# Sandwich layer on eight cores: first loads ahead, first tiles kept, and projection copies placed by an estimate of which engine is free

### Which function is being tuned?

```python
x = L0_attn_x                                   # [16, 2048, 1024] f32
# attention: 8 heads of key size 64, value size 128
n = layernorm(x)
q, k = (n @ Mq), (n @ Mk)                       # each [.., 512]
v = n @ Mv                                      # [.., 1024]
# the reshape (B,C,512)->(B,8,C,64) and the later ones are plain reshapes
att = softmax(q k^T / sqrt(64), axis=1)         # axis 1 of [B*H, q, c]: over the queries
x = x + layernorm(att v)
# feed-forward, hidden 3072, int32 weights scaled by 1/127
h = silu(layernorm(x) @ w_gate^T) * (layernorm(x) @ w_up^T)
x = x + layernorm(h @ w_down^T)
```

### Which lines change?

The results of the projections (`evac`) no longer take VectorE and ScalarE in turn: the program keeps an estimate of when each of the two is free (`busy`, from a cost given with each call) and gives the copy to the one that is free first. The x tiles 0 to 3 are loaded into `x1`, where the residual later reads them, so that they are not loaded a second time; the loads of x tiles 4 to 7 are issued together. The first loads of the attention (`load_qk(0)`, `load_qk(1)`, the first half of the first `load_v`) are issued during the projections of block 3 and not after them. The conversions of the gate and up weights are placed at other units, the scaling of the attention's result (`ln2`) is put 3.4 and not 2.2 us later on the virtual clock, and the down weights are loaded in 24 pieces instead of 12, from the second unit pair of the first feed-forward block on.

```diff
--- before.py
+++ after.py
@@ -42,6 +42,7 @@
         self.ops = {e: [] for e in self.ENGINES}
         self.now, self.pending, self.order = 0.0, [], 0
         self.beside = lambda share: None
+        self.busy = {"scalar": 0.0, "vector": 0.0}
         for e in ("tensor", "scalar", "vector", "gpsimd"):
             self.sem("c_" + e)
 
@@ -57,11 +58,16 @@
         self.count[inc] += amt
         return (inc, self.count[inc])
 
-    def act(self, fn, *waits):
-        return self.put("scalar", fn, waits, "c_scalar")
-
-    def dve(self, fn, *waits):
-        return self.put("vector", fn, waits, "c_vector")
+    def act(self, fn, *waits, cost=0.6, lag=0.0):
+        return self.put(self.loaded("scalar", cost, lag), fn, waits, "c_scalar")
+
+    def dve(self, fn, *waits, cost=0.6, lag=0.0):
+        return self.put(self.loaded("vector", cost, lag), fn, waits, "c_vector")
+
+    def loaded(self, eng, cost, lag):
+
+        self.busy[eng] = max(self.busy[eng], self.now + lag) + cost
+        return eng
 
     def pool(self, fn, *waits):
         return self.put("gpsimd", fn, waits, "c_gpsimd")
@@ -145,7 +151,6 @@
     q_w = [P.sem(f"q_w{i}") for i in range(5)]
     q_qks = [P.sem(f"q_qks{i}") for i in range(NBLK)]
     q_vs = [P.sem(f"q_vs{i}") for i in range(4)]
-    q_x1a = [P.sem(f"q_x1a{i}") for i in range(4)]
     q_qk = [P.sem(f"q_qk{i}") for i in range(2)]
     q_v = [P.sem(f"q_v{i}") for i in range(12)]
     q_x1 = [P.sem(f"q_x1{i}") for i in range(8)]
@@ -245,7 +250,7 @@
     def ln_apply(dst, src, mv, rs, s, *waits):
         return P.dve(lambda v: v.tensor_scalar(
             dst[:, :], src[:, :], mv[:, 2 * s:2 * s + 1], rs[:, s:s + 1],
-            AL.subtract, AL.mult), *waits)
+            AL.subtract, AL.mult), *waits, cost=0.85)
 
     def ln_shift(mv, rs, nb, s, ready):
 
@@ -254,30 +259,35 @@
 
     def ln_scale(dst, y, rs, nb, s, *waits):
         return P.act(lambda a: a.activation(dst[:, :], y[:, :], AF.Identity, bias=nb[:, s:s + 1],
-                                            scale=rs[:, s:s + 1]), *waits)
+                                            scale=rs[:, s:s + 1]), *waits, cost=1.3)
 
     def add_tile(xt, y, *waits):
         return P.dve(lambda v: v.tensor_tensor(xt[:, :], xt[:, :], y[:, :], AL.add), *waits)
 
 
+    x1_tok = {}
     xl_tok, xl_free, xn_tok, xn_read, xnT_tok, tp_free, proj_done = {}, {}, {}, {}, {}, {}, {}
 
     def load_x(T, *waits):
-        xl_tok[T] = P.dma("sync" if T < 8 else "scalar", xl[T % 4][:, :],
-                          x_hbm[T // 16, 128 * (T % 16):128 * (T % 16 + 1), :],
-                          q_xl[T % 4], *waits)
+
+        dst, q = (x1[T], q_x1[T]) if T < 4 else (xl[T % 4], q_xl[T % 4])
+        xl_tok[T] = P.dma("sync" if T < 8 else "scalar", dst[:, :],
+                          x_hbm[T // 16, 128 * (T % 16):128 * (T % 16 + 1), :], q, *waits)
+        if T < 4:
+            x1_tok[T] = xl_tok[T]
 
     def ln1(T):
 
         s = T % 4
-        ready = ln_stats(xl[s], bnA, mvA, vfA, rsA, s, EPS, xl_tok[T])
+        src = x1[T] if T < 4 else xl[s]
+        ready = ln_stats(src, bnA, mvA, vfA, rsA, s, EPS, xl_tok[T])
         busy = xn_read[T - 4] if T >= 4 else None
         ready = ln_shift(mvA, rsA, nbA, s, ready)
 
         def finish():
-            t = xl_free[T] = xn_tok[T] = ln_scale(xn[s], xl[s], rsA, nbA, s, ready, busy)
-            if T + 4 < 32:
-                load_x(T + 4, t, w_tok["k0"])
+            t = xl_free[T] = xn_tok[T] = ln_scale(xn[s], src, rsA, nbA, s, ready, busy)
+            if 8 <= T + 4 < 32:
+                load_x(T + 4, t)
 
         P.later(2.2, finish)
 
@@ -302,7 +312,7 @@
         if T in (0, 1, 2, 3, 4, 6) or T >= 20 and T % 2:
             t = P.dve(lambda v: v.tensor_copy(dst, bank[:, :]), done, over)
         else:
-            t = P.act(lambda a: a.copy(dst, bank[:, :]), done, over)
+            t = P.act(lambda a: a.copy(dst, bank[:, :]), done, over, cost=1.0, lag=0.5)
         xnT_tok[T] = t
         if T < 20:
             tp_free[T] = t
@@ -310,13 +320,11 @@
             bank_free[name] = t
 
 
-    evac_n = [0]
-
     def evac(dst, bank, done, *waits):
-        evac_n[0] += 1
-        if evac_n[0] % 2:
-            return P.dve(lambda v: v.tensor_copy(dst, bank), done, *waits)
-        return P.act(lambda a: a.copy(dst, bank), done, *waits)
+
+        if max(P.busy["vector"], P.now + 4 * MM) <= max(P.busy["scalar"], P.now + 4 * MM):
+            return P.dve(lambda v: v.tensor_copy(dst, bank), done, *waits, cost=0.75, lag=4 * MM)
+        return P.act(lambda a: a.copy(dst, bank), done, *waits, cost=0.7, lag=4 * MM)
 
     bank_free = {}
     qk_stored, v_stored, v_ev = {}, {}, {}
@@ -439,7 +447,7 @@
 
 
     qk_tok, v_tok, exp_tok, rs_tok, vs_tok, av_tok = {}, {}, {}, {}, {}, {}
-    s_done, x1_tok, x1_out, y2_tok = {}, {}, {}, {}
+    s_done, x1_out, y2_tok = {}, {}, {}
     x2T_tok, s_at, o_free = {}, [0.0], []
 
     def load_qk(G):
@@ -459,15 +467,16 @@
                             v_stored[2 * b + c, t % 2], av_tok[K - 6, c] if K >= 6 else None)
 
     def load_x1(n):
-        x1_tok[n] = P.dma("scalar" if n < 4 else "sync", x1[n % 8][:, :],
-                          x_hbm[n // 16, 128 * (n % 16):128 * (n % 16 + 1), :],
-                          q_x1a[n] if n < 4 else q_x1[n % 8],
+        if n < 4:
+            return
+        x1_tok[n] = P.dma("sync", x1[n % 8][:, :],
+                          x_hbm[n // 16, 128 * (n % 16):128 * (n % 16 + 1), :], q_x1[n % 8],
                           x1_out[n - 8] if n >= 8 else None, *(ramp_idle if 4 <= n < 8 else ()))
 
     def s_unit(K):
         G, t = K // 16, K % 16
         s_at[0] = P.now
-        if t == 0 and G + 1 < 16:
+        if t == 0 and 1 < G + 1 < 16:
             load_qk(G + 1)
         if t == 12:
             load_x1(2 * G)
@@ -488,7 +497,8 @@
         to = bass.AP(E, 1024 * (K % 4), [[10240, 128], [1024 * (4 + K % 6 - K % 4), 2], [1, 1024]])
         exp_tok[K] = P.act(
             lambda s: s.activation(to, S[:, :], AF.Exp, scale=0.125, accum_out=accx[:, K % 16:K % 16 + 1]),
-            done, av_tok[K - 4, 0] if K >= 4 else None, av_tok[K - 6, 1] if K >= 6 else None)
+            done, av_tok[K - 4, 0] if K >= 4 else None, av_tok[K - 6, 1] if K >= 6 else None,
+            cost=2.2, lag=0.7)
         P.later((9.0, 9.0, 6.5, 3.6)[K % 4], lambda: v_scale(K, 0))
         P.later((20.0, 15.5, 14.0, 11.0)[K % 4], lambda: v_scale(K, 1))
 
@@ -562,7 +572,8 @@
 
         def scale():
             t = [P.act(lambda e, part=part: e.activation(
-                part, part, AF.Identity, bias=nbB[:, s:s + 1], scale=rsB[:, s:s + 1]), shift)
+                part, part, AF.Identity, bias=nbB[:, s:s + 1], scale=rsB[:, s:s + 1]), shift,
+                cost=0.8)
                 for part in halves]
             P.later(1.3, lambda: residual(t))
 
@@ -583,7 +594,7 @@
             x2T_tok[n] = P.flip(dst, x2[d][:, :], q_x2T[4 * (blk % 2) + jj], t,
                                 *([up_done[blk - 2]] if blk >= 2 else ramp_idle if blk else ()))
 
-        P.later(2.2, scale)
+        P.later(3.4, scale)
 
     up_done = {}
 
@@ -767,6 +778,8 @@
     P.tick(1.75)
     ln1(1)
     load_w("k1", 2, wk, mk_hbm, 512, (4, 4), (0, 512))
+    for T in range(4, 8):
+        load_x(T, w_tok["k0"])
     P.tick(1.75)
     w_ready = [[w_tok["q"]], [w_tok["k0"], w_tok["k1"]]]
     ln1(2)
@@ -810,23 +823,27 @@
     norm_at = {17: 8, 18: 9, 19: 10, 20: 11,
                25: 12, 26: 13, 27: 14, 28: 15, 34: 16, 36: 17, 38: 18, 40: 19}
     turn_at = {24: 8, 25: 9, 26: 10, 27: 11, 33: 12, 34: 13, 35: 14, 36: 15, 49: 16, 51: 17, 53: 18, 55: 19}
-    early_conv = {22 + 5 * c: c for c in range(8)}
-    later_conv = {(4 + u // 16, u % 16): 8 + c for c, u in enumerate(4 + 7 * c // 2 for c in range(16))}
+    early_conv = {22 + 7 * c // 2: c for c in range(8)}
+    later_conv = {(4 + u // 16, u % 16): 8 + c for c, u in enumerate(8 + 10 * c // 3 for c in range(16))}
     for u, unit in enumerate(first + rest, 16):
         if u in turn_at:
             turn(turn_at[u])
         if u in norm_at:
             ln1(norm_at[u])
         unit()
+        if u == 50:
+            load_qk(0)
+            load_qk(1)
+        if u in (54, 56, 58):
+            for K in (u - 54, u - 53):
+                load_v(K, 0)
         if u in early_conv:
             convert(early_conv[u], ("c_tensor", P.count["c_tensor"]))
         P.tick(4 * MM)
     o_free += [bank_free["O0"], bank_free["O1"]]
     s_first += [tp_free[18], tp_free[19]]
-    load_qk(0)
     for K in range(6):
-        for c in range(2):
-            load_v(K, c)
+        load_v(K, 1)
 
 
     main = [0.0]
@@ -856,13 +873,8 @@
     ramp_idle = [proj_done[7], qk_stored[6], qk_stored[7], *(v_stored[p, h] for p in (2, 3) for h in range(2))]
 
     def load_wd(c, *waits):
-        src = bass.AP(wd_hbm.tensor, 2 * c * 131072, [[1024, 128], [131072, 2], [1, 1024]])
```

(14 more changed lines are left out.)

### What does the profiler show before the change?

The page is one execution under the profiler, slowest core; times in us unless marked ns, Lnnn a source line. Parts: engine busy times, 40 slices in busy tenths (PEclk is TensorE's granted clock), DMA queues, the critical chain, the costliest instruction groups (busy, mean ns, idle before and its releaser), DMA issues.

```text
span 1738.8 us, 32304 instructions; the slowest of 8 cores (1727.4 to 1738.8 us)
## 1 busy us (share of the span) xinstructions
PE 1656.8 (95%) x11072; PEld 798.8 (46%) x11072; DVE 945.8 (54%) x2131; ACT 816.1 (47%) x985; POOL 144.6 (8%) x271
## 2 busy tenths in 40 slices
PE   5998998999899999999999999999999999999998
PEld 3543444444344444444444444444444444444443
DVE  4433565647355655556565656564656565755433
ACT  3543665655344544555455545554455454542111
POOL 2111111101000000100010001000100010001000
PEclk9999999999899999999999999999999999999999
DMA  8898897879945664466436553755266625651531
GB/s 190 195 213 210 186 216 154 196 217 208 216 141 147 186 184 127 114 202 169 142 104 212 161 161 91 215 159 177 87 203 161 189 86 173 160 159 49 158 97 49
DMA packets 205375, 281.04 MB, mean 162 GB/s; under 512 B 48416, under 2 KB 126240, under 8 KB 205216
## 3 DMA queue, kind: packets, MB, share of 16 engines
q1 hardware_dynamic: 178704, 228.65, 46.1%
q0 software_dynamic: 13968, 23.07, 9.3%
q10 hardware_dynamic: 12544, 27.27, 5.3%
HBM read 260.05 MB, written 46.14 MB: 176 GB/s over the span
## 4 chain that ended last, share of the span: by engine, by line
PE 78%; DVE 8%; issue 4%; ACT 4%; DMA 3%; SPq 1%; POOL 1%; DVEq 0%; ACTq 0%; POOLq 0%
PE F L71 57%; PE O L71 14%; PE S L71 7%; DMA wgu<-gu_bf 2%; ACT E L490 1%; DVE y L531 1%; DVE x L571 1%; DVE bnB L551 1%; ACT y L564 1%; DVE hT L637 1%; DMA wq<-mq 1%; DVE th L614 1%; DVE vt L501 1%; SPq L78 1%; DMA qk<-qk_d 1%
## 5 line engine op out<-in xcount | busy, mean ns | idle before, releaser
L71 PE MATMUL F<-x2T,wgu 128*128 128x512 bf16 x3072 | 764.7, 380 | 22.9 <-DVE hT L637 9.9
L490 ACT ACTIVATE E<-S 128x2048 bf16<-128x2048 f32 x256 | 480.6, 1877 | 555.8 <-PE S L71 555.4
L71 PEld LDWEIGHTS F<-x2T,wgu 128*128 128x128 bf16 x3072 | 260.2, 97 | 367.1 <-issue 165.4
L71 PE MATMUL F<-wd_sb,hT 128*128 128x512 bf16 x1536 | 357.4, 379 | 0.0
L71 PEld LDWEIGHTS O<-vt,E 128*128 128x128 bf16 x4096 | 270.3, 98 | 133.9 <-issue 20.1
L614 DVE SCALAR_TENSOR_TENSOR th<-th,F 128x512 f32<-128x512 f32 x192 | 132.0, 688 | 360.8 <-ACT th L610 360.7
L71 PE MATMUL O<-vt,E 128*128 128x128 bf16 x4096 | 312.0, 219 | 10.5 <-DVE vt L501 5.6
L71 PEld LDWEIGHTS F<-wd_sb,hT 128*128 128x128 bf16 x1536 | 141.6, 98 | 167.9 <-issue 23.3
L501 DVE TENSOR_SCALAR vt<-vt,rsx 128x512 bf16<-128x512 bf16 x512 | 166.4, 349 | 47.8 <-DVE rsx L500 47.8
L71 PE MATMUL S<-qk 64*128 64x512 bf16 x1024 | 156.8, 385 | 13.0 <-ACT E L490 10.1
L531 DVE TENSOR_TENSOR y<-y,O 128x512 f32<-128x512 f32 x192 | 122.9, 681 | 65.9 <-PE O L71 65.9
(11 more groups left out here) (76 smaller groups left out, 903.1 us busy)
## 6 DMA issues: line engine op xcount, KB each, us to landing
wgu<-gu_bf SPq DMA_DIRECT2D x192, 512.0 KB, 4.6
vt<-v_d SPq DMA_DIRECT2D x512, 128.0 KB, 2.9
out<-x SPq DMA_DIRECT2D x31, 512.0 KB, 3.2
x<-x SPq DMA_DIRECT2D x28, 512.0 KB, 5.6
xl<-x ACTq DMA_DIRECT2D x24, 512.0 KB, 9.4
gu_bf<-gu POOLq DMA_DIRECT2D x24, 512.0 KB, 9.6
qk<-qk_d SPq DMA_DIRECT2D x16, 512.0 KB, 5.4
wd_sb<-wd POOLq DMA_DIRECT2D x12, 512.0 KB, 10.7
```

What stands on the lines that cost most here:

```text
L71: "tensor", lambda t: t.matmul(out, lhsT, rhs, start=start, stop=stop),
L490: lambda s: s.activation(to, S[:, :], AF.Exp, scale=0.125, accum_out=accx[:, K % 16:K % 16 + 1]),
```

### What were the times without the change?

| what | value |
|---|---|
| time, median of 3 runs | 1738.67 us (1735.37 to 1741.79) |
| profiled execution, its own time | 1740.38 us |
| span of its slowest core (7) | 1738.8 us |
| spans of all cores | 1727.4 to 1738.8 us |
| TensorE matmul busy (PE) | 1656.8 us, 95% of the span |
| VectorE busy (DVE) | 945.8 us, 54% |
| ScalarE busy (ACT) | 816.1 us, 47% |
| chain that ended last, by engine | PE 78%, DVE 8%, ACT 4%, issue 4%, DMA 3% |
| moved by DMA | 281.04 MB, mean 162 GB/s |

### What was predicted before the run?

TensorE, busy for 1656.8 of 1738.8 us, was taken to set the end. Terms of 5 us (first score unit), 5 us (copies) and 2 us (first feed-forward block) summed to 12 us: 1727 us, range 1717 to 1740.

### Faster or slower?

Run time went down by 0.91%.

The changed kernel takes 1723.9 us (median of 15 runs) against 1741.26 us for the kernel before on the same chips: ratio 0.9909, 95% interval 0.9887 to 0.9931, about 16 us faster. The profiled execution took 1718.75 us, its slowest core (3) 1717.0 us. TensorE's share of the chain that ended last rose from 78% to 83%.

A forecast was written before the change was run, and what follows sets the result against it.

The forecast's parts named there:

- The four reloads saved and the later scaling: Loads of x tiles not repeated, and the scaling in `ln2` placed later: counted as nothing.
- the stretch the prediction looked at: Mainly 130 to 600 us, where TensorE's waits and its time at a lower granted clock were said to lie.
- The early load of qk: First score unit: ending a 2.9 us wait for qk and much of about 3.4 us clock loss; counted 5 us.
- The 2.2 us wait for a key copy: In the 15 us from the first score unit: a TensorE wait included in the 5 us counted there.
- The copies: 130 to 400 us: copies on the engine free first take about a third of 17.2 us of waits, 5 us.
- The gate and up weights: First feed-forward block: 9.7 us of waits and 3.6 us at lower clock; smaller, earlier down-weight pieces gain 2 us.
- The way to a slower kernel: Earlier down-weight pieces double the 9.7 us wait and its clock loss, copies gain nothing: about 1748 us; slower: 0.08.

### Why was the prediction right in the time and wrong in the cause?

**The main cause.** The gain is that of one number: the scaling of the attention's result in `ln2` is put into ScalarE's order 3.4 and not 2.2 us behind the making of its inputs on the virtual clock, and what follows it moves with it. With that number alone changed in the kernel before, the ratio was 0.9872 (0.984 to 0.9903), about 22 us. With that number alone put back in the changed kernel, it was 1.0018 (0.9998 to 1.0038): nothing was left of the gain. Most of it lies between 600 and 1690 us, where TensorE was busy for 1071.15 us before and for 1086.32 us after. It works in two ways there. In the old place ScalarE stood at the scaling until GpSimd had made its input; the exponentials behind it came late, and TensorE waited for them for 8.4 us. And the residual's additions and statistics, which follow the scaling, stood before the hidden tile hT in VectorE's order; TensorE waited for hT for 8.6 us. In the new place both waits are gone, and 3.2 us of waits for the tanh tile remain. That the number is the cause was tried both ways; the two ways in which it works were read from the traces.

**"The four reloads saved and the later scaling I count as nothing."** This is the step that failed: the later scaling, put at nothing, was worth some 20 us. The page of the kernel before had a sign of it: 55.5 us of ScalarE's idle time stood before that scaling, nearly all ended by GpSimd, beside 10.1 us in which TensorE waited for the exponential and 9.9 us for hT. Those waits of TensorE were small and lay mostly outside the stretch the prediction looked at, and ScalarE was busy for only 47% of the span. The 55.5 us themselves are not the price: of the 47.1 us between 600 and 1690 us only five stands of 5.07 us made TensorE wait, for 1.6 to 1.7 us each. What the four reloads were worth was not tried by itself.

**The early load of qk, counted as a gain of 5 us, cost about 13 us.** The prediction saw the 2.9 us wait and the slow clock behind it, and both did go. But it took the load to be issued some twenty microseconds earlier, and did not ask what it would meet: it was issued at 49.5 us, 96 us earlier than before, because it waited for nothing but the storing of its data. There it shared the DMA engines with the second half of the value weights. These took 30.7 us to land in place of 19.6. The Trainium skill ("DMA: Bandwidth & Descriptors", Issuing engines are not separate DMA queues) says that transfers started by different engines run on the same 16 DMA engines and interleave; the 19.6 and 30.7 us agree. TensorE waited 10.2 us for the weights (4.0 to 10.5 us on the eight cores), and the granted clock averaged 0.88 from 60 to 130 us, a stretch in which the prediction expected next to no change. With the two qk loads made to wait for the value weights the ratio to the kernel before was 0.9835, with them in their old place 0.9833, against 0.9909 as changed: (0.9909 − 0.9835) × 1740 us = 13 us. And with the loads in their old place no core waited for qk, so the change did not need the early load to earn the term; what else removed the wait was not tried. The 2.2 us wait for a key copy that the prediction took into this term it also had in the next, and so counted twice.

**The copies, counted as 5 us.** TensorE's waits for the copies and for the value scaling from 130 to 400 us fell from 17.2 to 11.3 us. With the copies given to the two engines in turn again, they were 14.6 us, so about half of that fall is the placement's, and the ratio was 0.9915 (0.9888 to 0.9941) against 0.9909. The direction of the term is borne out by the waits; in the time the effect is too small to be made out.

**The gate and up weights, counted as 2 us.** The mechanism was named and its size too small: the 9.7 us wait went altogether, and TensorE gained 6.2 us from 440 to 600 us. On the eight cores that wait was 3.4 to 9.7 us before and nothing after; with the scaling moved alone it was 3.1 to 5.8 us, with everything but the scaling 0 to 5.3 us. So the rest of the change does the larger part, and it takes both to remove the wait on every core. Which of the rest (smaller pieces of the down weights, other places of the conversions) did its part was not tried. The way to a slower kernel that the prediction named, earlier pieces that double this wait, did not come.

**The sum.** 12 us were forecast and about 16 us measured: an uncounted gain of some 20 us stood against an uncounted loss of 13 us. What is left for all the rest, the counted terms among it, is 6 to 10 us, an estimate from the ratios: the changed kernel with its qk loads held back was 29 us faster than the kernel before, and 19 to 22 us of that are the scaling's. The forecast of 1727 us came near because two errors nearly cancelled; that was luck.

### What carries over to other kernels?

In an engine that works its queue in order, look for a small instruction whose idle time is ended by another engine, and see what stands behind it in the queue: here a place 1.2 us later on the program's clock was worth 1.3%. The idle time alone does not tell: in the changed kernel ScalarE still stands for 31.5 us (18.8 us before) between 600 and 1690 us at the scaling of the last layernorm, which also waits for GpSimd, nearly all of it behind the last exponential, and there TensorE waits for neither exponential nor hT. So look for the waits of the bottleneck too, and at the order of every engine that the moved call's followers go to. When a load is put earlier in the program, work out when its last wait is really over and which transfers are in flight then; if it is not needed soon, give it a wait of its own.

### What did the runs show of the hardware?

A DMA instruction that ScalarE issues can hold up its own arithmetic. In the changed kernel, between 99 and 119 us, while the DMA share was 0.99 to 1.04 (0.68 from 60 to 99 us):

```profile
99.07 7.06 ACTq L81 DMA_DIRECT2D v_d<-vst  x2
110.78 7.83 ACTq L81 DMA_DIRECT2D xl<-x  x1
118.70 1.01 ACT L315 COPY xnT<-tp 128x1024 bf16<-128x1024 bf16 x1 [8.01 <-issue]
```

Most issues on that queue take 0.33 to 0.39 us; two of these three took 6.10 and 7.83 us, and the copy behind the last came after 8.01 us in which ScalarE waited for nothing else that the profile shows. The kernel with the qk loads held back has a like stretch of two issues of 8.36 us, and right behind it the copy of xnT for which TensorE waited 7.9 us on the same core. Why these issues took so long stays open; that they make the wait was read from the traces and not tried.
